# Routing weights in a mixture-of-experts kernel: applied when an expert tile is evicted instead of in the last stage

**Trace summary.** How to read it: one execution, slowest core, us unless ns; L and a number is a source line. 1 busy time by engine, 2 the same in 40 slices (tenths; PEclk the granted TensorE clock), 3 DMA queues, 4 the chain that set the end, 5 groups by cost and what they waited for, 6 DMA issues and landing times.

```text
span 1070.5 us, 20895 instructions
## 1 busy us (share of the span) xinstructions
PE 1040.9 (97%) x6875; PEld 941.9 (88%) x6875; DVE 890.7 (83%) x2349; ACT 546.1 (51%) x1212; POOL 195.1 (18%) x249
## 2 busy tenths in 40 slices
PE   7999999999999999999868999999999999999998
PEld 7888888888888888888767999999999999999988
DVE  6988888777777877677678899999999999999878
ACT  2444444444344444443534665666666566656534
POOL 1001111101111011111121222222232222222210
PEclk9999999999999999999999999999999999999999
DMA  3354532336233353101405677667767766776867
GB/s 96 104 184 138 188 124 100 129 128 213 101 141 130 104 198 109 40 31 36 139 25 199 215 242 244 221 219 247 240 214 233 249 229 211 247 242 217 271 224 249
DMA packets 131199, 183.86 MB, mean 172 GB/s; under 512 B 15868, under 2 KB 95678, under 8 KB 131136
## 3 DMA queue, kind: packets, MB, share of 16 engines
q1 hardware_dynamic: 124320, 166.25, 46.8%
q0 software_dynamic: 6816, 16.83, 4.4%
HBM read 121.75 MB, written 63.12 MB: 173 GB/s over the span
## 4 chain that ended last, share of the span: by engine, by line
PE 86%; DVE 6%; DMA 3%; issue 2%; ACT 1%; SPq 1%; POOL 0%; DVEq 0%; POOLq 0%; ACTq 0%
PE ps_e L1046 12%; PE ps_o L1031 11%; PE ps_h L39 6%; PE ps_e L1048 6%; PE ps_h L41 6%; PE ps_h L40 6%; PE ps_s L39 6%; PE ps_s L41 6%; PE ps_s L40 6%; PE ps_o L1033 5%; PE ps_t L1016 5%; PE ps_m L39 2%; PE ps_m L40 2%; PE ps_m L41 2%; PE ps_x L891 2%
## 5 line engine op out<-in xcount | busy, mean ns | idle before, releaser
L1046 PE MATMUL ps_e<-w,midTh 128*128 128x512 f32 x624 | 226.0, 402 | 4.1 <-DVE midTl L1406 4.1
L736 ACT ACTIVATE mid<-ps_h,b1s 128x256 f32<-128x256 f32 x312 | 131.9, 479 | 172.4 <-PE ps_h L41 169.0
L1048 PE MATMUL ps_e<-w,midTl 128*128 128x256 f32 x624 | 176.7, 283 | 0.0
L708 POOL DMA_INDIRECT expert_rows<-esb,eidx x78 | 102.6, 1315 | 349.2 <-DVE esb L1433 327.8
L1046 PEld LDWEIGHTS ps_e<-w,midTh 128*128 128x128 f32 x624 | 118.2, 189 | 30.7 <-DVE midTl L1406 4.7
L783 ACT ACTIVATE scores<-scores,negm 128x512 f32<-128x512 f32 (+2 forms) x144 | 98.8, 687 | 80.5 <-DVE negm L1264 80.5
L1048 PEld LDWEIGHTS ps_e<-w,midTl 128*128 128x128 f32 x624 | 118.4, 190 | 0.0
L1258 DVE CUSTOM_DVE_ANT_0 scores<-ps_s,causal 128x512 f32<-128x512 f32 (+2 forms) x144 | 92.8, 645 | 26.8 <-PE ps_s L41 16.9
L1406 DVE TENSOR_TENSOR midTl<-mid,midTh 128x512 fp32r<-128x512 f32 x156 | 108.1, 693 | 5.3
L693 POOL DMA_INDIRECT routed_rows<-trow,slot x64 | 63.6, 994 | 230.2 <-DVE slot L1351 201.3
L1031 PE MATMUL ps_o<-V,PT0h 128*128 128x512 f32 x272 | 103.2, 413 | 1.8 <-DVE PT0l L1271 1.8
(11 more groups left out here) (216 smaller groups left out, 2806.8 us busy)
## 6 DMA issues: line engine op xcount, KB each, us to landing
scores<-in_L_ffn_W_dram SPq DMA_DIRECT2D x38, 1024.0 KB, 5.2
routed_rows<-pad SPq DMA_DIRECT2D x68, 514.0 KB, 4.9
w1r<-in_L_ffn_W_dram SPq DMA_DIRECT2D x19, 1024.0 KB, 5.3
w2r<-in_L_ffn_W_dram SPq DMA_DIRECT2D x19, 1024.0 KB
xr<-routed_rows SPq DMA_DIRECT2D x39, 257.0 KB, 2.7
yt<-expert_rows SPq DMA_DIRECT2D x16, 512.0 KB, 5.8
b2s<-in_L_ffn_b_dram SPq DMA_DIRECT2D x39, 128.0 KB, 3.0
xn<-in_L_attn_x_dram SPq DMA_DIRECT2D x16, 256.0 KB, 3.2
```

Source lines behind the costliest of these rows:

```text
L708: pool.indirect_dma_start(yk, bass.IndirectOffsetOnAxis(ap=eidx[p][:, s:s + 1], axis=0), esb[p][:, s, :], None, bounds_check=K2 * S - 1, o ...
L736: r = nc.scalar.activation(mid[:, h, :], ps_h[q % 2][:, k * TS:(k + 1) * TS], ACT.Relu, bias=b1s[p][:, h:h + 1])
L1046: pe.matmul(ps_e[p][s][:], mh, w2[wp][:, h].rearrange("q k d -> q (k d)"), start=(h == 0), stop=False)
L1048: last = pe.matmul(ps_e[p][s][:, 0:D], ml, w2[wp][:, h, 0, :], start=False, stop=(h == HC - 1))
```

**Timings so far.**

| what | us |
|---|---|
| median of 3 runs (range) | 1068.72 (1068.46 to 1069.85) |
| profiled execution: its time, its span | 1072.37, 1070.5 |
| busy in the span: PE, DVE, ACT, POOL | 1040.9, 890.7, 546.1, 195.1 |
| 700 to 1000 us (expert tiles): PE, DVE, ACT busy | 300.00, 278.04, 191.36 |
| 1020 to 1071 us (last stage): PE, DVE, ACT busy | 44.56, 41.07, 22.50 |

**Computes.**

```python
x = x + attention(layernorm(x))                      # 4096 x 256, causal, one head
t = layernorm(x) @ W_in + b_in
probs = softmax(t @ W_gate + b_gate)
topv, topi = top_k(probs, 2)
topv = topv / topv.sum(-1)                           # two routing weights for each row
route = zeros.at[rows, topi].set(topv)
mid = relu(einsum('nd,edh->neh', t, W1) + b1)        # 8 experts, 256 -> 1024
eout = einsum('neh,ehd->ned', mid, W2) + b2          # 1024 -> 256
x = x + einsum('ne,ned->nd', route, eout) @ W_out + b_out
```

**Patch.** A routed row carries its routing weight as number 258, written into `trow` instead of `route_w`. GpSimd copies it out beside the row index (`ewt`). ScalarE evicts the first half of `ps_e`, scaled by the weight; VectorE then adds the second half times the weight, and b2 times the weight. The last stage adds the two rows with one VectorE operation for each step; its ScalarE weighting is gone.

```diff
-    ROW = D + 1
+    ROW = D + 2
@@ GpSimd, scatter of routed rows, and store of a tile
                     pool.wait_ge(slots_ready, u + 1)
+                    pool.wait_ge(weights_ready, u + 1)
...
-                pool.tensor_copy(eidx[p][:], xr[p][:, :, D]).then_inc(idx_done, 1)
-                pool.wait_ge(idx_done, t + 1)
+                pool.tensor_copy(eidx[p][:], xr[p][:, :, D]).then_inc(wt_done, 1)
+                pool.tensor_copy(ewt[p][:], xr[p][:, :, D + 1]).then_inc(idx_done, 1)
+                pool.wait_ge(wt_done, t + 1)
@@ ScalarE, at the end of each tile (after split_w2)
+            def evict(t, p, head, last=False):
+                if not head:
+                    act.wait_ge(e_stored[p], 32 * half(t))
+                act.wait_ge(idx_done, t + 1)
+                for part, halves in enumerate(((0,), (1,)) if last else ((0, 1),)):
+                    act.wait_ge(e_full, t + 1 + part)
+                    for s in halves:
+                        r = nc.scalar.activation(esb[p][:, s, :], ps_e[p][s][:, 0:D], ACT.Copy,
+                                                 scale=ewt[p][:, s:s + 1])
+                    r.then_inc(e_half, 1)
@@ ScalarE, last stage
-            def weigh(h):
-                act.wait_ge(y_in[h % NB], 16 * (h // NB + 1))
-                if h >= NR:
-                    act.wait_ge(moe_done, h - NR + 1)
-                for t in range(2):
-                    last = nc.scalar.activation(part[h % NR][:, t, :], yt[h % NB][:, t, 0, :], ACT.Copy,
-                                                scale=route_w[:, 2 * h + t, 0:1])
-                last.then_inc(part_done, 1)
-            weigh(0)
-            weigh(1)
             for h in range(NH):
-                if h + 2 < NH:
-                    weigh(h + 2)
@@ VectorE, routing
-                    dve.tensor_copy(route_w[:, tiles, 0], gr[:, at])
-                    link(dve, dve.tensor_tensor(route_w[:, tiles, 1], gr[:, at], ge[:, at], ALU.mult))
+                    dve.tensor_copy(trow[:, at, 0, D + 1], gr[:, at])
+                    dve.tensor_tensor(trow[:, at, 1, D + 1], gr[:, at], ge[:, at], ALU.mult)\
+                       .then_inc(weights_ready, 1)
@@ VectorE, eviction of a tile
-                if not head:
-                    dve.wait_ge(e_stored[p], 32 * half(t))
                 for part, halves in enumerate(((0,), (1,)) if last else ((0, 1),)):
                     dve.wait_ge(e_full, t + 1 + part)
-                    for s in halves:
-                        r = dve.tensor_tensor(esb[p][:, s, :], ps_e[p][s][:, 0:D], b2s[p][:], ALU.add)
-                    r.then_inc(e_half, 1)
                     dve.wait_ge(e_half, t + 1 + part)
                     for s in halves:
-                        r = dve.tensor_tensor(esb[p][:, s, :], ps_e[p][s][:, D:2 * D], esb[p][:, s, :], ALU.add)
+                        r = dve.scalar_tensor_tensor(esb[p][:, s, :], ps_e[p][s][:, D:2 * D], ewt[p][:, s:s + 1],
+                                                     esb[p][:, s, :], ALU.mult, ALU.add)
+                    r.then_inc(e_low, 1)
+                    dve.wait_ge(e_low, t + 1 + part)
+                    for s in halves:
+                        r = dve.scalar_tensor_tensor(esb[p][:, s, :], b2s[p][:], ewt[p][:, s:s + 1],
+                                                     esb[p][:, s, :], ALU.mult, ALU.add)
                     r.then_inc(e_out, 1)
@@ VectorE, last stage, weigh(h)
-                dve.wait_ge(part_done, h + 1)
-                for t in range(2):
-                    last = dve.scalar_tensor_tensor(moe[h % NR][:, t, :], yt[b][:, t, 1, :],
-                                                    route_w[:, 2 * h + t, 1:2], part[h % NR][:, t, :],
-                                                    ALU.mult, ALU.add)
-                last.then_inc(moe_done, 1)
+                dve.wait_ge(y_in[b], 16 * (h // NB + 1))
+                dve.tensor_tensor(moe[h % NR][:], yt[b][:, :, 0, :], yt[b][:, :, 1, :], ALU.add)\
+                   .then_inc(moe_done, 1)
```

More of the change, by code:

```diff
@@ L254, in build_kernel @@
         ident = sbk("ident", [P, P], F32)
-        route_w = sbk("route_w", [P, NT, K2], F32)
         star = sbk("star", [1, 4, E], F32)
@@ L299, in build_kernel @@
             pad = sb("pad", [P, 2, ROW], F32)
+            weights_ready = sem("weights_ready")
             b1_rows = sb("b1_rows", [P, P], F32)
@@ L410, in build_kernel @@
         eidx = [sbk(f"eidx{p}", [P, 2], U32) for p in range(2)]
+        ewt = [sbk(f"ewt{p}", [P, 2], F32) for p in range(2)]
         XG = 8
@@ L451, in build_kernel @@
             e_half = sem("e_half")
+            e_low = sem("e_low")
             e_out = sem("e_out")
             idx_done = sem("idx_done")
+            wt_done = sem("wt_done")
             e_stored = [sem(f"e_stored{p}") for p in range(2)]
@@ L477, in build_kernel @@
             yt = [sb(f"yt{p}", [P, 2, K2, D], F32) for p in range(NB)]
-            part = [mid[:, 2 * p:2 * p + 2, :] for p in range(NR)]
             moe = [sb(f"moe{p}", [P, 2, D], F32) for p in range(NR)]
@@ L485, in build_kernel @@
             y_in = [sem(f"y_in{p}") for p in range(NB)]
-            part_done = sem("part_done")
             moe_done = sem("moe_done")
@@ L674, in _ @@
             link(pool.memset(pad[:], 0.0))
-            pool.memset(pad[:, :, D:ROW], NOWHERE).then_inc(consts, 1)
+            pool.memset(pad[:, :, D:D + 1], NOWHERE).then_inc(consts, 1)
             for it in plan:
@@ L815, in _, with tile @@
                     rows_hi(0)
-            def tile(t, p, splits, last, late=False, first=False):
+            def tile(t, p, splits, last, late=False, first=False, head=False):
                 for q in range(HQ if first else 0, HQ):
@@ L830, in tile @@
                         split_w2(t, 1 - p, q)
-            tile(0, 0, False, False, first=True)
-            tile(1, 1, True, False, True)
+                evict(t, p, head, last)
+            tile(0, 0, False, False, first=True, head=True)
+            tile(1, 1, True, False, True, head=True)
             n = (NTILES - 3) // 2
@@ L1353, in _ @@
                     u = it[1]
-                    at, tiles = slots_of(u, NT), tiles_of(u)
+                    at = slots_of(u, NT)
                     dve.wait_ge(gate_exp, u + 1)
```

**Effect.** Change in run time: +1.1%.

| | before | after |
|---|---|---|
| median | 1068.84 us (1068.46 to 1069.85) | 1081.21 us (1079.37 to 1082.72) |
| ratio, 95% interval | | 1.0114, 1.0095 to 1.0132 |
| span of the profiled execution | 1070.5 us | 1080.1 us |

The change made the kernel slower by about 12.4 us. The forecast was 3.4 us faster.

A forecast was written before the change was run, and what follows sets the result against it. TensorE was taken to bound the expert tiles, VectorE the last stage. Terms: 0 for 39 tiles, 0.25 - 2.7 - 1.0 = -3.4 us, giving 1065.3 us (1062.5 to 1068.8); faster 0.70, within 0.2% 0.20, slower 0.10.

The forecast's parts named there:

- 0 for the 39 tiles: Expert tiles: later eviction falls into 0.68 us of VectorE idle time and behind ready split hidden rows, so costs 0 us.
- 1.2 us had been said: Expert-tile eviction: VectorE waits for ScalarE first, so its expert rows are ready about 1.2 us later.
- The strongest way to the other side: Expert tiles: ScalarE's eviction delays relu and split; TensorE waits 0.15 us in 37 tiles, 5.5 us lost, 1070.9 us; slower 0.10.
- 1.0 us at its start: Start of last stage: the ScalarE weighting before the first addition goes, saving about 1.0 us.
- 2.7 us from 14 steps: Last stage: one 685 ns addition replaces two 479 ns weighted operations, 0.2 us less per step, 2.7 us in 14.
- the 0.25 us that had been forecast for the last tile: Last expert tile: four weighted VectorE operations, each 0.06 us slower, add 0.25 us that nothing hides.

**Why the prediction was wrong.**

**The main cause.** The kernel became 12.4 us slower because the eviction of an expert tile now ends 1.2 us later and is followed by one more GpSimd copy, and the load of the next weights is chained behind both. W1 is issued 5.58 us before ScalarE needs it instead of 7.46 us, while its landing takes 4.8 to 7.3 us. Ten times in 35 tiles ScalarE then stood at the cast of that W1 with relus queued behind it, and ten times TensorE waited for a relu; 11 tiles (these, and one right behind the longest) exceed the others by 13.0 us in sum. The new eviction by itself is not the cost: with the weight loads moved forward in both kernels, the tiles took 11.77 us with it and 11.75 us without (1074.9 and 1073.6 us in all). With the weight loads moved ahead of the wait for GpSimd's copies, the changed kernel's tiles fell from 12.15 to 11.77 us on average, none long; with nothing but a later start of GpSimd's index copy, the kernel before rose by 21.6 us, with 17 long tiles.

**"0 for the 39 tiles" was the step that failed.** The prediction held that a later eviction is hidden by VectorE's idle time and by hidden rows that stand ready, and counted nothing for it in the tiles; measured were 13.0 us. The sizes under it were good: ScalarE's pass takes 471 ns, the weighted VectorE operations 479 and 482 ns, and the end of the eviction moved by 1.18 us against W1's need, where 1.2 us had been said. But the prediction followed that delay only to the hidden rows that TensorE multiplies next. The end of the eviction also releases GpSimd's scatters, these the copy of the row index, and that the SyncE loads. The prediction does not name this second path, and so put it at nothing without a reason. The profile before had it: SyncE waited for that copy in every tile. From SyncE's waits between 600 and 1000 us (total, times, longest), before and after:

```profile
SPq L598 <- POOL eidx L704: 53.4, 34, 2.6
```

```profile
SPq L599 <- POOL ewt L707: 74.0, 33, 3.2
```

A wait in all 34 tiles on the queue that brings the weights says that the issue moves one for one with what it waits for; what was missing was its distance to the need (7.46 us) beside the slowest landing (7.2 us). There was almost none to give. Of the 1.88 us lost, 1.18 come from the later eviction and 0.70 from GpSimd; no run took the two apart.

**GpSimd's copies were not counted at all.** The copy of the index went from 258 to 1052 ns in the median, and the copy of the weight came on top (the second scatter got shorter, 1.56 to 1.17 us in the median). The index copy now starts while VectorE is in a split of the next W1, and ends with it:

```profile
722.91 1.22 DVE L1119 TENSOR_TENSOR w10l<-scores,w10h 128x1024 fp32r<-128x1024 f32 x1
```

This split ended at 724.12 and the copy that began at 723.11 at 724.16. In the eight tiles where the index copy began ahead of the split (248 to 262 ns) and the split had begun by the time of the weight copy, that one took 1.19 us, again until the split's end. The Trainium skill, in SBUF — State Buffer, section "Who interferes with whom", says that a VectorE instruction with two SBUF inputs contends with a GpSimd instruction that reads SBUF, and that the order of issue decides which of the two blocks. The trace agrees for GpSimd: its copy ended 0.04 us behind the split above, and the copies that began ahead of a split took their 0.26 us.

**The strongest way to the other side had the right victim and the wrong culprit.** It said that ScalarE's eviction, queued ahead of the relu, would delay it, at 5.5 us (its terms then make 1070.8 us, not 1070.9). It does not: ScalarE finished the eviction and still waited 0.5 us for TensorE ahead of the first relu in all 34 tiles. The relu that was late was the second one, behind the W1 cast.

**A stall costs more than its wait.** After the 1.95 us of idling, TensorE's granted clock went to the lower level:

```profile
705.60:707.60 2.00, 0.05 (x2) 0.03 (x1) 0.79 (x1) 1.86 (x4) 1.70 (x3) 1.00 0.92 242
708.40:711.20 2.80, 2.80 (x14) 2.70 (x13) 2.75 (x4) 2.01 (x6) 0.01 (x1) 0.50 0.52 138
712.00:720.00 8.00, 8.00 (x56) 7.39 (x55) 5.40 (x11) 3.98 (x8) 0.00 (x0) 1.00 0.61 220
```

These are stretches of the changed kernel, with the granted clock as the third number from the end: 1.00, then 0.50, which is 1.2 GHz, then 1.00 again. That tile took 14.75 us, 2.98 above the others, for a wait of 1.95, and the tile behind it, in which nothing waited for weights, was 0.77 us longer than the others. Of the ten waits only this one, the longest, was followed by the lower clock. In the kernel before with a later start of GpSimd's index copy, TensorE's two longest waits were followed by it, 1.91 us ahead of the first of these stretches and 2.09 us ahead of the second; after its other, shorter waits in the tiles the clock stayed at 1.00:

```profile
687.00:690.00 3.00, 3.00 (x13) 2.71 (x13) 2.93 (x5) 2.68 (x7) 0.24 (x1) 0.50 0.00 0
912.00:915.00 3.00, 3.00 (x15) 2.80 (x14) 2.97 (x5) 2.40 (x6) 0.10 (x1) 0.50 0.02 8
```

In sum the ten waits of the changed kernel were 9.2 us and the long tiles' excess 13.0 us. Of the 3.8 us between them 1.8 us lie in the two tiles with the lower clock. The other nine tiles each took some 0.2 us more than their wait, which no run explains.

**The last stage gained less than forecast, and its gain was given back ahead of it.** Forecast were 3.7 us: 1.0 us at its start, where ScalarE's weighting goes, and 2.7 us from 14 steps. The start came out: the first addition began 0.02 instead of 0.97 us behind the landing of its rows. The steps were over-sized: 14 of them, from the first to the 15th residual addition, took 26.0 instead of 27.9 us, 1.9 us less. With the plain addition put alone into the kernel before, the times fell by 3.6 us, but in its trace 14 steps took only 0.7 us less, and against a run with the old last stage and the same granted clock of 1.00 at its start, the stage was 1.4 us shorter (37.8 against 39.2 us). That the times came so close to 3.7 us is in part luck.

In the changed kernel the stretch from the first landed rows to the end fell from 40.6 to 38.1 us. But those rows landed 2.1 us later after the last tile's row cast (28.5 against 26.4 us). The loads of the attention rows `xall` wait in SyncE's queue behind the eviction two tiles before the last; issued 1.2 us later, they landed 1.6 us later (15.5 against 13.9 us), and VectorE adds the bias to them ahead of the last eviction:

```profile
1028.96 2.29 DVE L1399 TENSOR_TENSOR xall<-xall,bo 128x2048 f32<-128x2048 f32 x1 [2.52 <-DMA xall<-x_after_attention]
1031.17 0.48 DVE L1430 SCALAR_TENSOR_TENSOR esb<-ps_e,ewt,esb 128x256 f32<-128x256 f32 x1
1031.69 0.48 DVE L1435 SCALAR_TENSOR_TENSOR esb<-b2s,ewt,esb 128x256 f32<-128x256 f32 x1
```

The four weighted operations added the 0.25 us that had been forecast for the last tile; the other 1.6 us of delay in that eviction are the later loads, and the load of the expert rows itself took 4.0 instead of 3.8 us. This is read from the traces; no run moved the loads of `xall` alone. So even with its tiles back at 11.77 us the changed kernel gains nothing: against the kernel before with the same order of loads it was 1.3 us slower.

**What to carry to other kernels.**

When an operation moves to another engine or ends later, follow every semaphore that its end raises, not only the one to the next compute step: here the way over the store and an index copy to the prefetch queue set the time. For each prefetch, put the distance from issue to need beside the slowest landing in the trace, not beside the median, since a queue in program order turns each late one into a stall of all that stands behind it. A load whose buffer is already free should not stand in a queue behind one whose buffer is not, but look at what it then displaces: moved ahead, the weights delayed the first rows by more than 5 us.

**What was not expected of the hardware.**

The copy of 128x2 row indices on GpSimd took mostly 0.26 or 1.05 us, depending on where VectorE stood. Loads of 1 MB by the same queue, in the same place of each tile, landed after 4.8 to 7.3 us. One idle stretch of TensorE of 1.95 us was followed by 2.8 us and more at half its clock, and two others, of 1.91 and 2.09 us, by a clock of 0.50 as well.
